# A three-layer graph network on one core: one-number message rows, one-hots of four tiles, and elementwise work on pairs of tiles

## What was changed

- Rows of `msg` have 257 numbers: only the target is left beside the message. The share is multiplied into the message in `products` (layers 1 and 2), the weight in `to_rows` (layer 3).
- The one-hots are plain (0 or 1), and one VectorE instruction makes those of four tiles, in every layer. `far`, `local` and the one-hots on ScalarE are gone; `one_hot` has room for eight tiles.
- The 4x4 products lie in another order, and the second sum of a message in layer 2 is made on VectorE instead of GpSimd.
- `ps_o` (layers 1 and 3) and `ps_x` hold four tiles instead of two, and `relu`, `to_xT`, `slanted` and `leaky` work on two tiles at once.
- SyncE issues the four windows of a group together; the last scaling in layer 3, on GpSimd before and after, counts in a semaphore of its own. Leads are shifted.

```diff
 SHIFTS = 2 * RUN + 1
 BLOCK = 4 * P
 AHEAD = 384
-FIELDS = 4
...
         win = sb("win", [P, U, ROW])
-        local = sb("local", [P, U])
-        one_hot = sb("one_hot", [P, 4, P])
-        far = sb("far", [P, 2, P])
+        one_hot = sb("one_hot", [P, 2, BLOCK])
         junk = sb("junk", [P, 4, D])
-        slant = sb("slant", [P, 2, D])
+        slant = sb("slant", [P, 2, 2 * D])
         st_sum, st_neg, st_sq, st_root = (sb(f"st_{a}", [P, U]) for a in ("sum", "neg", "sq", "root"))
         st_rstd, st_shift, st_ysq, st_clip = (sb(f"st_{a}", [P, U]) for a in ("rstd", "shift", "ysq", "clip"))
...
+        def slot(to, k):
+            return to[:, k // 2 % 2, k % 2 * D:k % 2 * D + D]
+
+        def out_slot(n, k):
+            return ps_o[:, k % 2, 0:D] if n == 1 else slot(ps_o, k)
+
+        def pair_slot(to, k):
+            return to[:, k // 2 % 2, 0:2 * D]
+
+        def pair_of(ring, k):
+            return ring[:, k - 1:k + 1, :].rearrange("p j d -> p (j d)")
+
+        def in_halves(to, c, run):
+            return to[:, c, :].rearrange("p (b r) -> p b r", r=run)
...
-            def window(n, rows):
-                def op(v, k, w):
+            def windows(n, rows):
+                def op(v, k, w):
+                    if k % QUAD:
+                        return
                     u = v - n * T
                     if k % 8 == 0:
                         b = n * z.BLOCKS + min(u // 8 + 1, z.BLOCKS - 1)
                         sp.wait_ge(fast.stored[b % 2], 16 * (b // 2 + 2))
-                    if k % QUAD == 0:
-
-                        sp.wait_ge(o_ps, v + QUAD - 1 - U + 1 + U)
-                    start = sp.value_load(start_i[0:1, u:u + 1], min_val=0, max_val=z.OWN + z.NP - P)
-                    sp.dma_start(win[0:rows, k, :], msg[bass.ds(start, rows), :]).then_inc(win_in[k // QUAD], 16)
+
+                    sp.wait_ge(o_ps, v + QUAD - 1 - U + 1 + U)
+                    _, first_rows = nc.values_load_multi_w_load_instructions(start_i[0:1, u:u + QUAD],
+                                                                             engines=[mybir.EngineType.SP])
+                    for j, first in enumerate(first_rows):
+                        sp.dma_start(win[0:rows, k + j, :], msg[bass.ds(first, rows), :]).then_inc(win_in[k // QUAD], 16)
                 return op
...
             def store(n, to):
                 def op(v, k, w):
                     if k % QUAD == QUAD - 1:
-                        sp.wait_ge(final, v + 1 + U)
+                        if n < 2:
+                            sp.wait_ge(final, v + 1 + U)
+                        else:
+                            sp.wait_ge(final_last, v - 2 * T + 1 + U)
                         sp.dma_start(quad_rows(to, v // QUAD - n * z.QUADS),
...
-                    run_ahead(sp, [(kinds(fast, 0), 44), (store_messages(fast, 0), 26),
-                                   (load(0, ring_a, x_in, lambda q: xT[q], o_ps, 0), 12), (window(0, rows), 9),
+                    run_ahead(sp, [(kinds(fast, 0), 43), (store_messages(fast, 0), 25),
...
-                    run_ahead(sp, [(kinds(fast, 1), 54), (store_messages(fast, 1), 35),
...
+                    run_ahead(sp, [(kinds(fast, 1), 54), (store_messages(fast, 1), 34),
...
-                    run_ahead(sp, [(store_messages(fast, 2), 40),
+                    run_ahead(sp, [(store_messages(fast, 2), 39),
                                    (load(2, ring_a, x_in, lambda q: quad_rows(mid, q), summed, T), 20),
-                                   (window(2, rows), 23), (store(2, out), 0)], z, 2, loop=False)
+                                   (windows(2, rows), 22), (store(2, out), 0)], z, 2, loop=False)
...
-        def message_sum(eng, engine, m, n):
+        def fill_targets(engine, n, k, w):
...
+
+        def message_sum(dve, m, n):
             def op(v, k, w):
                 if k % 2:
                     return
                 i, c = w * 8 + k // 2, k // 2
                 if k % 8 == 0:
-                    eng.wait_ge(m.stored[k // 8], (w + 1) * 16)
-                    if engine is nc.gpsimd:
-                        eng.nop(nofuse=True)
-                    fill_fields(engine, n, k, w)
-                eng.wait_ge(m.pair, i + 1 + U)
-                if engine is nc.gpsimd:
-                    eng.nop(nofuse=True)
-                engine.tensor_tensor(blk[:, k // 8, c % 4, 0:D], pair[:, c % 4, 0:D], pair[:, c % 4, D:2 * D],
-                                     ALU.add).then_inc(m.raw, 1)
+                    dve.wait_ge(m.stored[k // 8], (w + 1) * 16)
+                    fill_targets(nc.vector, n, k, w)
+                dve.wait_ge(m.pair, i + 1 + U)
+                nc.vector.tensor_tensor(blk[:, k // 8, c % 4, 0:D].rearrange("p (b o) -> p b o", o=BI),
+                                        in_halves(pair, c % 4, 8)[:, :, 0:4], in_halves(pair, c % 4, 8)[:, :, 4:8],
+                                        ALU.add).then_inc(m.raw, 1)
             return op
...
                     pool.wait_ge(m.raw, i - 4 + 1 + U)
                     pool.nop(nofuse=True)
-                    nc.gpsimd.tensor_tensor(pair[:, c % 4, :], prod[:, c % 2, 0:W4 // 2], prod[:, c % 2, W4 // 2:W4],
-                                            ALU.add).then_inc(m.pair, 1)
...
             def finish(v, k, w):
-
                 pool.wait_ge(shifted, v // QUAD - z.QUADS + 1)
                 pool.wait_ge(stored[k // QUAD], (w + 1) * 16)
                 pool.nop(nofuse=True)
                 nc.gpsimd.tensor_scalar(ring_d[:, k, :], ring_b[:, k, :], st_rstd[:, k:k + 1], st_shift[:, k:k + 1],
-                                        ALU.mult, ALU.add).then_inc(final, 1)
+                                        ALU.mult, ALU.add).then_inc(final_last, 1)
...
-                    run_ahead(pool, stage(fast, 48, 35), z, n, loop=False)
+                    run_ahead(pool, stage(fast, 48, 37), z, n, loop=False)
...
                         act.wait_ge(m.stored[k // 8], (w + 1) * 16)
-                        nc.scalar.copy(blk[:, k // 8, :, D:ROW], fields[:, at(chunk_of(k, w, 2), 4), :])
+                        nc.scalar.copy(blk[:, k // 8, :, D:ROW].rearrange("p j f -> p (j f)"),
+                                       target[:, at(chunk_of(k, w, 2), 4)])
                     act.wait_ge(m.q_ps, i - 2 * z.CHUNKS + 1 + U)
-                    nc.scalar.copy(blk[:, k // 8, c % 4, 0:D], ps_q[:, c % 2, 0:D]).then_inc(m.raw, 1)
-                return op
-
-            def node_far(v, k, w):
-
-                act.wait_ge(local_ready, w * 4 + k // QUAD + 1 + U)
-                act.wait_ge(hot_ready, v - 2 + 1 + U)
-                j = k % QUAD
-                nc.scalar.activation(far[:, k % 2, :], iota[:, j * P:(j + 1) * P], ACT.Abs,
-                                     bias=local[:, k:k + 1]).then_inc(far_ready, 1)
-
-            def node_hot(n, factor):
-                def op(v, k, w):
-                    act.wait_ge(far_ready, v - (T if n == 2 else 0) + 1 + U)
-                    act.wait_ge(o_ps, v - 4 + 1 + U)
-                    nc.scalar.activation(one_hot[:, k % 4, :], far[:, k % 2, :], ACT.Relu, bias=win[:, k, D + factor:D + factor + 1],
-                                         scale=win[:, k, D + MINUS:D + MINUS + 1]).then_inc(hot_ready, 1)
+                    nc.scalar.mul(blk[:, k // 8, c % 4, 0:D], ps_q[:, c % 2, 0:D],
+                                  weight_in[:, at(chunk_of(k, w, 2))]).then_inc(m.raw, 1)
                 return op
             def to_xT(v, k, w):
+                if k % 2 == 0:
+                    return
                 act.wait_ge(xT_ps, v - T + 1 + U)
                 act.wait_ge(o_ps, v - 4 + 1 + U)
-                nc.scalar.copy(hT[:, k % 4, :], ps_x[:, k % 2, 0:D]).then_inc(xT_ready, 1)
+                nc.scalar.copy(pair_of(hT, k % 4), pair_slot(ps_x, k)).then_inc(xT_ready, 2)
             def relu(v, k, w):
+                if k % 2 == 0:
+                    return
                 act.wait_ge(o_ps, v + 1 + U)
                 act.wait_ge(stored[k // QUAD], (w + 1) * 16)
-                nc.scalar.activation(ring_d[:, k, :], ps_o[:, k % 2, 0:D], ACT.Relu).then_inc(final, 1)
+                nc.scalar.activation(pair_of(ring_d, k), pair_slot(ps_o, k), ACT.Relu).then_inc(final, 2)
...
-            def finish(v, k, w):
-                act.wait_ge(shifted, w * 4 + (k // QUAD - z.QUADS) + 1)
-                act.wait_ge(stored[k // QUAD], (w + 1) * 16)
-                nc.scalar.activation(ring_d[:, k, :], ring_c[:, k, :], ACT.Identity, bias=st_shift[:, k:k + 1],
-                                     scale=st_rstd[:, k:k + 1]).then_inc(final, 1)
+            def finish(res):
+                def op(v, k, w):
+                    act.wait_ge(shifted, w * 4 + (k // QUAD - z.QUADS) + 1)
+                    act.wait_ge(stored[k // QUAD], (w + 1) * 16)
+                    nc.scalar.activation(ring_d[:, k, :], res[:, k, :], ACT.Identity, bias=st_shift[:, k:k + 1],
```

(172 more changed lines are left out.)

28 lines of the change are left out of this document (11 added, 17 removed).

## The computation

```python
# layers 1 and 2: mean over the edges of a relation, then 64 blocks of 4x4
out = x @ root + bias
for r in range(16):
    mask = edge_type == r
    s = segment_sum(x[src] * mask, dst); cnt = segment_sum(mask, dst)
    h = s / maximum(cnt, 1)
    out += einsum('nbi,bio->nbo', h.reshape(N, 64, 4), W[r]).reshape(N, 256)
x1 = relu(layer(x, W1, root1, bias1))
x2 = layernorm(x + layer(x1, W2, root2, bias2))
# layer 3
nb  = segment_sum(edge_weight * x2[src], dst)
o   = x2 @ W1.T + b1 + (nb + nb * x2) @ W2.T + b2
o   = leaky_relu(o, 0.2); o = o / max(norm(o), 1e-12)
out = layernorm(x2 + o)
```

## The kernel as it stood

| | before |
|---|---|
| time, median of 3 | 2720.7 us (2715.29 to 2725.99) |
| profiled execution | 2714.39 us, span 2712.7 us |
| busy PE / PEld / DVE / ACT / POOL | 83% / 65% / 69% / 67% / 56% |
| granted TensorE clock, mean | 0.968 |
| DMA | 674.07 MB, mean 248 GB/s |

### Its profile

How to read it: one execution, slowest core, us unless ns; L and a number is a source line. 1 busy time by engine, 2 the same in 40 slices (tenths; PEclk the granted TensorE clock), 3 DMA queues, 4 the chain that set the end, 5 groups by cost and what they waited for, 6 DMA issues and landing times.

```text
span 2712.7 us, 60414 instructions
## 1 busy us (share of the span) xinstructions
PE 2246.2 (83%) x10594; PEld 1756.4 (65%) x10594; DVE 1881.9 (69%) x5253; ACT 1813.4 (67%) x5841; POOL 1529.3 (56%) x1627
## 2 busy tenths in 40 slices
PE   1788889889875899989888984888888888888886
PEld 0566667667653777777677773666766666666674
DVE  7666666666617999999999950566666666666666
ACT  1455555555541777777677772788888888888887
POOL 3322222223118777777777716577777777777743
PEclk9999999999986999999999996999999999999998
DMA  3888888888856999999999974566666666666663
GB/s 111 253 268 284 271 272 280 275 275 283 277 176 201 313 324 320 328 320 324 312 320 320 324 242 148 185 220 218 220 215 219 213 214 212 220 214 212 210 204 142
DMA packets 303521, 674.07 MB, mean 248 GB/s; under 512 B 46805, under 2 KB 171013, under 8 KB 303282
## 3 DMA queue, kind: packets, MB, share of 16 engines
q1 hardware_dynamic: 265554, 569.63, 62.3%
q0 software_dynamic: 37824, 103.12, 14.9%
HBM read 440.01 MB, written 232.60 MB: 248 GB/s over the span
## 4 chain that ended last, share of the span: by engine, by line
PE 33%; DMA 16%; issue 14%; SPq 12%; DVE 11%; ACT 9%; POOL 4%; DVEq 1%; ACTq 1%; POOLq 0%
PE ps_o L1125 17%; DMA win<-msg 13%; PE ps_o L1130 8%; SPq L400 6%; PE ps_w L1099 3%; PE ps_w L1072 3%; SPq L401 3%; PE ps_x L1108 2%; POOL pair L539 2%; DVE prod L869 2%; ACT junk L672 2%; DVE junk L958 2%; SPq L410 2%; DVE ring_b L979 2%; ACT slant L692 2%
## 5 line engine op out<-in xcount | busy, mean ns | idle before, releaser
L1130 PE MATMUL ps_o<-win,one_hot 128*128 128x256 f32 x2352 | 709.0, 383 | 0.0
L647 ACT ACTIVATE far<-const,local 128x128 f32<-128x128 f32 x784 | 312.0, 398 | 382.9 <-DVE local L915 380.5
L869 DVE TENSOR_TENSOR prod<-ps_w,gath 128x1024 f32<-128x1024 f32 x392 | 476.9, 1217 | 39.5 <-POOL pair L539 18.4
L1130 PEld LDWEIGHTS ps_o<-win,one_hot 128*128 128x128 f32 x2352 | 452.8, 193 | 63.3 <-DVE one_hot L923 0.2
L1125 PE MATMUL ps_o<-root_sb,ring_a 128*128 128x256 f32 x1568 | 419.8, 391 | 82.5 <-ACT ring_d L666 82.5
L509 POOL DMA_INDIRECT gath<-in_x,src_idx x196 | 207.7, 1060 | 480.0 <-DVE prod L869 472.6
L1125 PE MATMUL ps_o<-root_sb,hT 128*128 128x256 f32 x1568 | 413.9, 387 | 77.5 <-DVE ring_c L931 67.9
L661 ACT COPY hT<-ps_x 128x256 f32<-128x256 f32 x784 | 284.4, 363 | 283.8 <-PE ps_x L1108 283.1
L1125 PE MATMUL ps_o<-w_sb,hT 128*128 128x256 f32 x1568 | 415.0, 387 | 37.6 <-DVE ring_c L953 37.4
L580 POOL TENSOR_SCALAR ring_d<-ring_b,st_rstd,st_shift 128x256 f32<-128x256 f32 x392 | 275.3, 709 | 245.6 <-DVE st_shift L948 242.1
L1125 PEld LDWEIGHTS ps_o<-root_sb,ring_a 128*128 128x128 f32 x1568 | 301.9, 195 | 162.7 <-issue 105.6
(11 more groups left out here) (110 smaller groups left out, 3578.3 us busy)
## 6 DMA issues: line engine op xcount, KB each, us to landing
win<-msg SPq DMA_DIRECT2D x1176, 97.5 KB
msg<-blk SPq DMA_DIRECT2D x147, 520.0 KB, 5.0
ring_a<-in_xT SPq DMA_DIRECT2D x98, 512.0 KB, 6.7
hidden<-ring_d SPq DMA_DIRECT2D x98, 512.0 KB, 3.8
ring_a<-hidden SPq DMA_DIRECT2D x98, 512.0 KB, 6.1
ring_b<-in_x SPq DMA_DIRECT2D x98, 512.0 KB
mid<-ring_d SPq DMA_DIRECT2D x98, 512.0 KB, 3.5
ring_a<-mid SPq DMA_DIRECT2D x98, 512.0 KB, 4.0
```

What stands on the lines that cost most here:

```text
L647: nc.scalar.activation(far[:, k % 2, :], iota[:, j * P:(j + 1) * P], ACT.Abs, bias=local[:, k:k + 1]).then_inc(far_ready, 1)
L869: nc.vector.tensor_tensor(prod[:, c % 2, :].rearrange("p (i b o) -> p i b o", i=BI, o=BI), ps_w[:, c % 2, :].rearrange("p (i b o) -> p i b ...
L1130: nc.tensor.matmul(ps_o[:, k % 2, 0:D], one_hot[:, k % 4, :], win[:, k, 0:D], start=False, stop=True).then_inc(o_ps, 1)
```

## Expected

The prediction took TensorE to bound the first and third layers and the DMA engines the second. Gains of 60 + 10 + 140 = 210 us gave 2,510 us, range 2,410 to 2,620 us.

## On the chip

Slower: a run takes 3.8% more time than it did.

The changed kernel takes 2824.11 us (median of 4 runs, 2812.89 to 2831.87) against 2717.99 us; the ratio is 1.0383, with a 95% interval of 1.0337 to 1.0429. It is slower by 3.8%; its profiled span is 2818.2 us, its mean granted clock 0.917.

The account below looks back on a forecast made before the run.

Parts of the forecast that it names:

- TensorE then sets the pace, with 729 of 850 us: Third layer: with ScalarE relieved, TensorE becomes the limit, 874 us by its busy share, taken as 880 us.
- one wait, VectorE's for the windows: Third layer: the new leads take VectorE's wait for window loads several tiles later; no separate size given.
- the size of the relief: Third layer: 140 us less, from 1,019 us to 880 us.
- only three numbers of 260 shorter: Second layer: VectorE sheds its one-hots, but DMA engines are full and rows hardly shorter, so only 10 us gained.
- the 60 forecast: First layer: issuing four windows together loosens VectorE's wait for window loads; 721 us becomes 660, 60 us less.
- both floors of the forecast: First layer: least times from busy shares, 632 us by TensorE and 627 us by DMA.
- The rival named: Third layer: some 0.7 us a tile of post-processing lies open, 1,149 us; kernel near 2,840 us; slower had chance 0.05.

## Review

### Why the prediction was wrong

It forecast 2,510 us (2,410 to 2,620) and faster with 0.92; the kernel took 2,824 us, 3.8% more than before.

- **The main cause: in the third layer a load stands behind a store in SyncE's queue, and the change wants that load two tiles earlier.** The change moved the third layer's transposes of the loaded rows from 16 to 18 tiles ahead of the tile that is finished, and left the load's lead at 20. SyncE issues the load after the store of four finished tiles, which waits for GpSimd's last scaling; that comes behind products that wait for the transposes, which wait for the load. This loop takes 23.64 us for 8 tiles, 2.96 us a tile, and TensorE stands some 5.2 us in each round. With the leads back at 16 and all else of the change kept the kernel took 2,549 us, 275 less; with the load merely put ahead of the store in SyncE's order, and the transposes still early, 2,528 (one run).
- **The step that failed** was "TensorE then sets the pace, with 729 of 850 us", 880 us for the third layer. It followed one wait, VectorE's for the windows, through the new leads, and put every other wait at nothing; the lead of the transposes against that of their load was in the diff and was not set beside it. From first to last product the layer took 1,116 us, 115 more than before. With the leads put back it took 854, 147 less than before, where 140 was forecast: the size of the relief was right. How much of it came from ScalarE's one-hots and how much from the work on pairs no run tells, and TensorE still waited 36 us in 600 for the load.
- **The second step that failed: a row "only three numbers of 260 shorter" was taken for a small gain in bytes, 10 us in the second layer.** With rows of 257 numbers SyncE's other transfers get slower in the first two layers: the packets of 4,096 bytes, of loads and stores that keep their size, took 215 ns in the mean against 174 with rows of 260 in the first layer, and 195 against 172 in the second. With the rows lengthened again, three numbers unused, and nothing else undone, the kernel took 2,686 us, 138 less than the changed kernel: 68 in the first layer and 72 in the second, by their products. The second layer, forecast 10 us faster, came out 37 slower (814 us for 777); with the long rows it takes 742, 35 faster, although the DMA engines had stood at 1.00 before. The second layer's transposes were moved too, from 11 to 13 tiles ahead of a load whose lead stayed at 20, and TensorE waits there for the load, 70 us in 550 and with the long rows 35, where it waited for none before; no run put that lead back, so what it costs isn't known.
- **The first layer** gained 40 us of the 60 forecast; with rows of 260 numbers it gains 107. That is under both floors of the forecast, 632 us by TensorE and 627 by the DMA engines: the layer took 597 us from first to last product, 603 by its pace of 1.54 us a tile. The floors were made of shares of busy time, and what these stand for moved: TensorE's granted clock went from 0.96 to 1.00, and the DMA engines moved 328 GB/s at a share of 0.99, for 276 at 0.87.
- **The rival named, that TensorE waits for the work on pairs,** had the right sign and the wrong mechanism; that its 2,840 us lies near the measured 2,824 is luck. The wide instructions are on the loop (0.61 and 0.70 us of 23.64), but with the pairs in place and the leads put back the layer ran at 2.24 us a tile, against 2.60 before.
- Undoing either cause alone brings the changed kernel below the one before, by 6.4% with the leads back and by 1.1% with the long rows; undoing both gives 2,401 us, 0.883 of before. The two gains, 275 and 138 us, add to 413, and 423 was measured: they are separate causes.
- A side theory fell: that the kernel before was already held by the loop over the store. With its transposes one tile earlier it lost some 23 us (one run), not 100, and TensorE waited for ScalarE's copies, not for the load.

What stays open: why rows of 257 numbers slow the other transfers, by the stores of the messages or by where the reads of the windows begin. The length of a read is ruled out: with 257 numbers read from rows of 260 the kernel took 2,681 us (one run). One sign points to the stores, without showing it: in the third layer, with the DMA engines at 0.60 and 0.59, a store of messages landed 6.0 us after its issue with rows of 257 and 4.4 with rows of 260, read whole or in part, though its packets took 171 and 172 ns.

### What to carry to other kernels

When a change shifts leads, list for every load its own lead, what the issuing queue waits for ahead of it, and the lead of its consumer; the distance between load and consumer is the slack, and a store that sits ahead of the load in the same queue ties it to the end of the pipeline. If every engine is less busy than before and the clock has dropped, as in the third layer here, look for such a loop: find the one transfer that an engine waits for, and read the chain until it closes. Don't trim a few bytes off a row in memory without measuring the new pitch where the DMA engines are already near full: here the trimmed rows' own packets took no longer, and the others did.

### What the runs showed of the hardware

- Rows of 1,028 bytes pitch, stored as 4,112 bytes a partition, against 1,040 and 4,160: in the first layer 292 GB/s at a DMA share of 0.97 against 328 at 0.99 (100 to 650 us), that is 301 against 331 GB/s for fully busy engines; in the second 299 at 0.96 against 329 at 0.96. Fewer bytes took longer.
- The slower packets are not those of the rows. Mean times of a packet in SyncE's queue, from the DMA records of the two traces (100 to 650, 900 to 1450 and 1800 to 2250 us):

| packet | first layer, 257 / 260 | second | third |
|---|---|---|---|
| a row of a window, 1,028 / 1,040 bytes | 61 / 64 ns | 60 / 60 | 57 / 58 |
| a store of messages, 4,112 / 4,160 bytes | 171 / 172 ns | 193 / 165 | 171 / 172 |
| the other loads and stores, 4,096 bytes | 215 / 174 ns | 195 / 172 | 200 / 199 |

  The 20,422 packets of 4,096 bytes in the first stretch, at 41 ns more each and over 16 engines, make some 52 us of its 550: an estimate, and most of the difference between 1.73 and 1.54 us a tile. With rows of 260 in memory and 257 read they took 173 and 174 ns, with rows of 257 and the leads back 211 and 193. In the third layer, where the engines are at 0.60, there is no difference.
- The waits cost twice. In one round of the third layer's loop (2203 to 2227 us) TensorE waited 5.04 us for the load; after it two transposes took 0.69 us and four matmuls 1.71 us. With the leads back, after a shorter wait for the same load (2121 to 2127 us, granted clock 1.00), the chain has 0.44 and 0.87 us for them. The granted clock is 0.86 over the third layer and 0.58 in the 6 us after the wait, so part of that work ran at the lower of the two levels, 1.2 of 2.4 GHz:

```profile
2207.00:2213.00 6.00, 5.36 (x18) 4.39 (x19) 0.00 (x0) 0.00 (x0) 3.14 (x4) 0.58 0.95 304
```

  The two tiles of a round took 5.41 us on the chain, where those with the leads back took 0.44 + 0.87 + 0.43 + 0.22 + 0.86 + 0.43 = 3.25: some 2.2 us of the 23.64 are the clock's, by this sum an estimate. The Trainium skill, "TensorE: Matmul & The Clock Gate", Part 1, says that the clock falls to half after an idle stretch. The trace agrees, with 0.58 behind a wait of 5.04 us, 0.86 over the layer that waits so in every round, and 0.99 with that wait cut to 36 us in 600.
- The same 98 loads of 512 KB in the second layer landed in 6.1 us in the median before and in 8.9 us after, with the DMA engines at 1.00 and 0.96: the share of busy time alone doesn't tell how long a transfer takes.
